# Diagonal tables of B for the second direction: from GpSimd products to DMA through an image in DRAM

## The diff under test

A DRAM tensor d_img of 128 rows has the layout of D1. SyncE fills it with zeros from a zero tile, then, once B of direction 1 is there, writes its values onto the diagonals with two DMAs (one per half of the tokens, 57 partitions x 32 floats each, one float at a time in DRAM), and then fetches the four groups into D1. ScalarE writes B of direction 1 in the order q, b, n to suit. The two fetches of C for direction 1 are put before and after the first table's. GpSimd's four spreads of direction 1 are gone, and it clears the zero tile at the start.

```diff
+IMG = T // 2 * B * STATES
...
-POOL_AT = (5, 6, 11, 15)
...
+        blank = sb("blank", [128, HALF * B * STATES])
...
+        def img_diagonal(h):
+
+            row = GROUPS * IMG
+            return bass.AP(d_img.tensor, 64 * h * row, [[row + 1, HALF], [HALF, GROUPS * B * STATES]])
...
-            for d in range(2):
+            def c_store(d):
                 sp.wait_ge(s["rows%d" % d], 1)
                 sp.dma_start(c_rows[d].rearrange("n (x c) -> n x c", c=HALF), rows[NS:2 * NS, d, :, 0:HALF])\
                   .then_inc(s["c_out"], 16)
+
+            def c_fetch(d, k):
+                n0, n1 = ((0, STATES), (STATES, NS))[k]
                 sp.wait_ge(s["c_out"], 16 * (d + 1))
-                for k, (n0, n1) in enumerate(((0, STATES), (STATES, NS))):
-                    sp.dma_start(cbc[:, d, n0:n1, :],
-                                 c_rows[d:d + 1, n0:n1, :].to_broadcast([128, n1 - n0, NT]))\
-                      .then_inc(s["c_in%d" % (2 * d + k)], 16)
+                sp.dma_start(cbc[:, d, n0:n1, :], c_rows[d:d + 1, n0:n1, :].to_broadcast([128, n1 - n0, NT]))\
+                  .then_inc(s["c_in%d" % (2 * d + k)], 16)
+
+            def img_fetch(q):
+                sp.wait_ge(s["cells"], 32)
+                sp.dma_start(D1[:, q * IMG:(q + 1) * IMG], d_img[:, q * IMG:(q + 1) * IMG]).then_inc(s["d1_%d" % q], 16)
+
+            c_store(0)
+            c_fetch(0, 0)
+            c_fetch(0, 1)
+            sp.wait_ge(s["blank"], 1)
+            sp.dma_start(d_img.rearrange("p (q n) -> p q n", q=GROUPS),
+                         blank[:].rearrange("p (o n) -> p o n", o=1).to_broadcast([128, GROUPS, IMG]))\
+              .then_inc(s["img"], 16)
+            c_store(1)
+            sp.wait_ge(s["img"], 16)
+            sp.wait_ge(s["bT1"], 1)
+            for h in range(2):
+                sp.dma_start(img_diagonal(h), bT[64 * h:64 * h + HALF, 1, :], allow_slow_non_contiguous=True)\
+                  .then_inc(s["cells"], 16)
+            c_fetch(1, 0)
+            img_fetch(0)
+            c_fetch(1, 1)
+            for q in range(1, GROUPS):
+                img_fetch(q)
...
+            gp.memset(blank[:], 0.0).then_inc(s["blank"], 1)
+            gp.wait_ge(s["blank"], 1)
...
-                if k // 2 in POOL_AT:
-                    gp.wait_ge(s["bT1"], 1)
-                    spread(1, POOL_AT.index(k // 2))
...
-                    ac.activation(bT[:, 1, :], bank(TURN, 128, B * NS), ACT.Copy).then_inc(s["bT1"], 1)
+                    ac.activation(bT[:, 1, :].rearrange("p (q b n) -> p b q n", q=GROUPS, b=B),
+                                  bank(TURN, 128, B * NS).rearrange("p (b q n) -> p b q n", q=GROUPS, b=B), ACT.Copy)\
+                      .then_inc(s["bT1"], 1)
...
-                        pe.wait_ge(s["D1"], q + 1)
+                        pe.wait_ge(s["d1_%d" % q], 16)
...
+    d_img = nc.dram_tensor("d_img", (128, GROUPS * IMG), _mybir.dt.float32, kind="Internal").ap()
```

More of the change, by code:

```diff
@@ L68, in fusion_block @@
 def fusion_block(nc, pat_in, wtok_in, c96_in, txt_in, win_in, c128_in, wdt_in, wout_in, wqk_in, wv_in, wp_in, wg2_in,
-                 qc_in, mask_in, back_in, out, c_rows):
+                 qc_in, mask_in, back_in, out, c_rows, d_img):
     ctx = ExitStack()
@@ L248, in fusion_block @@
                  "ld_txt ld_win ld_winz ld_128 ld_wdt ld_wout ld_tail const zero_col ones cen tap warm minus eye "
-                 "patch tok mean cenM cenA sqA varA varT lnT rstdT rstdA inp xinc conv conv2 diagc0 diagc1 cv1 xcs xp rows0 rows1 "
-                 "c_out c_in0 c_in1 c_in2 c_in3 negA0 negA bt bT0 bT1 D0 D1 turn dT0 dT1 dT2 dTd dx skip "
+                 "blank img cells d1_0 d1_1 d1_2 d1_3 patch tok mean cenM cenA sqA varA varT lnT rstdT rstdA inp xinc conv conv2 diagc0 diagc1 cv1 xcs xp rows0 rows1 "
+                 "c_out c_in0 c_in1 c_in2 c_in3 negA0 negA bt bT0 bT1 D0 turn dT0 dT1 dT2 dTd dx skip "
                  "attz dtp xabs xexp xlog w s1 s2 dtv dtuv bu bu_half dA hs hc hc_last ysum ysum_last yturn tail yg0 yg1 ygT back0 back1 zp zs "
@@ L341, in _, with spread @@
             gp.tensor_tensor(y, y, bt(tap[:, 1, :])[:, :, 1:T], ALU.add).then_inc(s["tap"], 1)
-            def spread(d, q):
-                b_cols = bT[:, d, :].rearrange("p (b n o) -> p b n o", b=B, o=1)
-                gp.tensor_tensor(diag_b(d)[:, q], eye[:].rearrange("p (x y c) -> p x y c", x=1, y=1)
+            def spread(q):
+                b_cols = bT[:, 0, :].rearrange("p (b n o) -> p b n o", b=B, o=1)
+                gp.tensor_tensor(diag_b(0)[:, q], eye[:].rearrange("p (x y c) -> p x y c", x=1, y=1)
                                  .to_broadcast([128, B, STATES, HALF]),
                                  b_cols[:, :, q * STATES:(q + 1) * STATES, :].to_broadcast([128, B, STATES, HALF]),
-                                 ALU.mult).then_inc(s["D%d" % d], 1)
+                                 ALU.mult).then_inc(s["D0"], 1)
             gp.wait_ge(s["eye"], 1)
@@ L352, in _ @@
             gp.wait_ge(s["dtuv"], 1)
-            spread(0, 0)
+            spread(0)
             def weigh(k, n):
@@ L366, in _ @@
                     gp.wait_ge(s["dtuv"], DK)
-                    spread(0, 1 + SPREAD0.index(k // 2))
+                    spread(1 + SPREAD0.index(k // 2))
                 d, q, _, _ = unit_of(k)
@@ L1325 @@
     c_rows = nc.dram_tensor("c_rows", (2, NS, NT), _mybir.dt.float32, kind="Internal").ap()
-    fusion_block(nc, *args, out, c_rows)
+    d_img = nc.dram_tensor("d_img", (128, GROUPS * IMG), _mybir.dt.float32, kind="Internal").ap()
+    fusion_block(nc, *args, out, c_rows, d_img)
     r = _run(nc, per_core, core_ids=list(range(CORES)))
```

## What the kernel has to compute

```python
def _selective_scan(u, dt, A, B, C, D):        # u, dt: b d l;  B, C: b n l, n = 16 states
    def step(h, inp):
        u_t, dt_t, B_t, C_t = inp
        dA = jnp.exp(dt_t[..., None] * A)
        h = h * dA + dt_t[..., None] * B_t[:, None, :] * u_t[..., None]
        y = jnp.einsum('bdn,bn->bd', h, C_t)
        return (h, y)
...
out = out_f + out_r[:, :, ::-1]
```

## The kernel as it stood

| | |
|---|---|
| median of 3 runs | 107.58 us (106.96 to 108.39) |
| profiled execution, its own time | 108.18 us |
| its span (slowest core), all cores | 106.4 us, 104.1 to 106.4 us |
| busy: PE, DVE, ACT, POOL | 91.1, 78.1, 73.9, 64.9 us |
| granted TensorE clock | 1.00 (0.998 on one core) |
| scans on DVE | 48, 49.3 us |
| products with C on POOL | 25 instructions, 45.2 us |
| `spread` on POOL | 8, 7.7 us |
| DMA | 3420 packets, 7.05 MB |

### Its profile

One profiled execution on the slowest core, in us unless ns is written; L12 is line 12 of the kernel. 1 busy time (PEld: TensorE's weight loads), 2 busy tenths in 40 slices (PEclk: granted clock), 3 DMA queues, 4 the chain that ended last, 5 costly groups with the idle time before them and its releaser, 6 DMA issues.

```text
span 106.4 us, 2315 instructions; the slowest of 8 cores (104.1 to 106.4 us)
## 1 busy us (share of the span) xinstructions
PE 91.1 (86%) x856; PEld 64.1 (60%) x856; DVE 78.1 (73%) x131; ACT 73.9 (69%) x182; POOL 64.9 (61%) x63
## 2 busy tenths in 40 slices
PE   5959999988989899989898688868987899998850
PEld 1356894754566666765656557645754597666650
DVE  0002189799999976899999999989999831689520
ACT  4000777799999989999997999999930106938510
POOL 7500894130899999977666999999999500400000
PEclk9999999999999999999999999999999999999999
DMA  2899850106870000788000000000000000000011
GB/s 76 167 260 267 174 122 24 31 0 122 280 307 0 0 6 6 99 229 374 9 0 0 6 0 0 0 6 0 0 0 6 0 0 0 6 0 0 0 41 35
DMA packets 3420, 7.05 MB, mean 66 GB/s; under 512 B 1248, under 2 KB 2275, under 8 KB 3152
## 3 DMA queue, kind: packets, MB, share of 16 engines
q1 hardware_dynamic: 3296, 6.81, 23.9%
q10 hardware_dynamic: 112, 0.09, 0.3%
HBM read 6.68 MB, written 0.21 MB: 65 GB/s over the span
## 4 chain that ended last, share of the span: by engine, by line
PE 50%; DVE 22%; issue 8%; POOL 8%; DMA 6%; ACT 2%; SPq 1%; DVEq 1%; POOLq 0%
PE ps L866 48%; DVE hs L705 11%; POOL hc L360 7%; DMA early<-in_wtok 6%; DVE dt L736 2%; DVE spr L729 1%; DVE prob L845 1%; POOL D L345 1%; DVE ps L636 1%; PE ps L932 1%; DVE nmax L816 1%; DVE zT L753 1%; DVE dtu L740 1%; PE ps L1146 0%; PE ps L1218 0%
## 5 line engine op out<-in xcount | busy, mean ns | idle before, releaser
L705 DVE TENSOR_TENSOR_SCAN hs<-dA,ps 128x456 f32<-128x456 f32 x48 | 49.3, 1084 | 2.2 <-PE ps L866 1.5
L360 POOL TENSOR_TENSOR hc<-hs,cbc 128x912 f32<-128x912 f32 (+1 forms) x25 | 45.2, 1832 | 4.5 <-DVE dtu L740 3.1
L413 ACT ACTIVATE dA<-dt,negA 128x226 f32<-128x226 f32 x96 | 37.3, 473 | 1.0 <-DVE dt L736 0.9
L866 PE MATMUL ps<-D,early 57*128 57x228 f32 x192 | 30.4, 394 | 3.4 <-DVE hs L705 2.5
L866 PE MATMUL ps<-c,hc 64*114 64x64 f32 (+1 forms) x360 | 21.0, 226 | 3.4 <-POOL hc L360 2.9
L866 PEld LDWEIGHTS ps<-c,hc 64*114 64x114 f32 (+1 forms) x360 | 17.1, 132 | 10.9 <-POOL hc L360 7.1
L866 PEld LDWEIGHTS ps<-D,early 57*128 57x128 f32 x192 | 14.6, 186 | 8.0 <-DVE hs L705 4.9
L345 POOL TENSOR_TENSOR D<-eye,bT 128x456 f32<-128x456 f32 x8 | 7.7, 962 | 6.6 <-DVE dtu L687 6.6
L866 PE MATMUL ps<-warm 128*128 128x512 bf16 (+1 forms) x34 | 9.0, 389 | 1.3 <-POOL warm L296 1.3
L319 POOL TENSOR_TENSOR D<-c 128x512 f32<-128x512 f32 (+1 forms) x4 | 3.6, 930 | 6.7 <-DMA c<-in_c 6.7
L443 ACT ACTIVATE sq<-cenA 96x228 f32<-96x228 f32 x2 | 0.7, 385 | 8.9 <-DVE cenA L618 8.9
(11 more groups left out here) (171 smaller groups left out, 133.1 us busy)
## 6 DMA issues: line engine op xcount, KB each, us to landing
cbc<-c_rows SPq DMA_DIRECT2D x2, 1368.0 KB, 9.5
cbc<-c_rows SPq DMA_DIRECT2D x2, 456.0 KB, 5.8
early<-in_wtok SPq DMA_DIRECT2D x2, 288.0 KB, 4.6
win<-in_win SPq DMA_DIRECT2D x2, 288.0 KB, 6.9
wqk<-in_wqk SPq DMA_DIRECT2D x1, 312.0 KB
wout<-in_wout SPq DMA_DIRECT2D x1, 288.0 KB, 7.3
c<-in_c SPq DMA_DIRECT2D x1, 262.0 KB, 6.8
early<-in_pat SPq DMA_DIRECT2D x1, 216.0 KB, 2.9
```

The source lines that it names most:

```text
L360: gp.tensor_tensor(o.rearrange("p (b n t) -> p b n t", b=n, t=T), x.rearrange("p (b n t) -> p b n t", b=n, t=T), c, ALU.mult).then_inc(s[" ...
L413: ac.activation(dst[:, n, :, lo:hi], bt(dt[:, d, i, :])[:, :, lo:hi], ACT.Exp, scale=negA[:, d, i, q * STATES + n:q * STATES + n + 1]).the ...
L705: ve.tensor_tensor_scan(o, a, b_, 0.0, op0=ALU.mult, op1=ALU.add).then_inc(s["hs"], 1)
L866: return pe.matmul(o, w, x, start=start, stop=stop, **kw)
```

## Expected

The prediction took VectorE to set the pace in the recurrence. From 107.6 us it took 0.5 for lighter GpSimd work and added 10 (scan 24 8 us late, 2 for the C fetch and second table): 117 us, range 106.5 to 137.

## Timing with the edit

Run time went up by 9.8%.

The kernel takes 118.11 us (median of 4, 117.71 to 118.27) for 107.52 before (median of 4): a ratio of 1.098, 95% interval 1.091 to 1.106. It is 10.6 us slower. The profiled execution took 117.71 us, its span is 115.9 us.

A forecast was written before the change was run, and what follows sets the result against it.

The forecast's parts named there:

- VectorE bounds the second direction, so less work on GpSimd gives back only 0.5 us: Recurrence of direction 1: VectorE scans almost without gaps, so taking 1.9 us off GpSimd returns about 0.5 us.
- the two spreads at 41.6 and 44.4 us, which it had counted as free: Two of GpSimd's four removed spreads, said to come before waits on VectorE; only the other two, 0.95 and 0.97 us, counted.
- The scatters take 18 us and land at 61 us: Writes of B's values (the cells) into DRAM: 1,216 packets on each of three engines, 18 us plus 1.5 us to start.
- The price of 15 ns a packet: Cost of one small packet, read from the store of C rows: 80 packets took 3.7% of 16 engines over 2 us.
- The cost is three engines instead of 16: Scatters over 57 partitions (3 x 19) were expected on three engines, 18 us; over 16 engines 3.4 us and nothing late.
- were the scatters spread over all 16 engines, everything would land by 50 us and the time would be 107 us: The other side of the forecast: scatters on all engines; 107 us, or 105 if VectorE's gaps around 40 us also closed.
- The first table lands 3 us after the cells, at 64 us: Fetch of the first 228 KB table, after B's values (the cells) reach DRAM at 61 us: there at 64 us.
- Scan 24, the first of the second direction, starts at 65 us, 8 us late: VectorE's first scan of direction 1, at 56.95 us before, follows the table at 65 us; TensorE wants it at about 56.
- The large fetch of C and the second table cost 2 us more: Large C fetch queues behind the cells, second table behind it: there at about 73 us, wanted by the scans at 71.
- the other risk named: A 4-byte write into DRAM may cost several times the 15 ns of a 228-byte one, giving 130 us and more.

## Looking back

### Why the prediction was right in outcome, and which of its terms were off

The kernel takes 118.1 us where 117 (106.5 to 137) was forecast. The main cause is the one named: B of the second direction is written onto the diagonals one float at a time, as 3,648 packets of 4 bytes into DRAM. They take 15.7 us from issue to landing, and TensorE's first product with a table starts 10.3 us later than before. With the same transfers but 114 packets of 128 bytes the kernel took 106.29 us. Several steps behind the sum were off, and that the total came so near is in part luck. Term by term:

- **VectorE bounds the second direction, so less work on GpSimd gives back only 0.5 us.** Right in kind, but mis-sized. With only the packets made few, so that the tables were on time, the kernel was 1.1 us faster than before (106.29 and 107.36 us, ratio 0.986, interval 0.979 to 0.994). VectorE's own stretch, from its operation over 128 x 684 at 47 us to zT at the end of the recurrence, shrank by 2.0 us on every core. Why the kernel's time fell by less is not shown. The gap of 0.46 us in the scans closed, as forecast, and 0.5 us of shorter waits between scans went too. What the prediction missed is that VectorE's other operations ran longer beside GpSimd's products: 1.14 us instead of 0.84 over 128 x 684, 0.87 instead of 0.53 for one dt, 1.94 instead of 1.47 for the last two products. Two of these lie behind the two spreads at 41.6 and 44.4 us, which it had counted as free.
- **The scatters take 18 us and land at 61 us.** Right in kind, too long: 15.7 us, landing at 57.1 us. The price of 15 ns a packet came from a store of 228-byte packets, and three engines were to work on one packet each. The 4-byte packets took 22 ns each, but 5.6 were in flight on average, which gives 259 packets a microsecond. The two errors largely cancel.
- **The cost is three engines instead of 16.** Half right, and here a step of the prediction failed: "were the scatters spread over all 16 engines, everything would land by 50 us and the time would be 107 us". Issued as 48 and 9 partitions in place of 57, the same packets took 12.9 us on the slowest core (9.8 to 12.9 us on the eight) and the kernel 114.18 us. The 4-byte packets had then gone by 48 us, but they were reported as landed only at 53.6 us. The statement is true only of SBUF as the target: there 57 partitions took 9.3 us (112.57 us), and 48 and 9 took 4.6 us (106.37 us). The Trainium skill, "DMA: Bandwidth & Descriptors", section "Why a DMA increments its semaphore by 16 and not by 1", says that a transfer uses the largest number of engines up to 16 that divides the slowest dimension of both its sides, which is three for 57. The traces agree in kind: a load over 97 partitions kept 6.8% of 16 engines busy, which is one, and the share rose from 35% with 57 partitions to 90% between 43 and 45 us with 48 and 9. But 35% is 5.6 of 16 and not three; more engines or several packets at a time on one would both give that, and the traces don't name engines. The Trainium skill, "DMA: Bandwidth & Descriptors", section "Why small descriptors are slow (HBM only)", puts the penalty on DRAM alone. The 22 ns into DRAM against 9.0 ns into SBUF agree in direction; but 3,648 packets into SBUF still took 9.3 us, where 114 into DRAM took 2.1 us.
- **The first table lands 3 us after the cells, at 64 us.** Its fetch took 6.05 us, as it stood behind the fetch of C, which SyncE had got rid of only after 7.09 us. It landed at 63.15 us, since the cells had come 3.9 us earlier than forecast. With C ahead of the scatters the table's fetch took 3.77 us, but the kernel 120.03 us.
- **Scan 24, the first of the second direction, starts at 65 us, 8 us late.** It started at 69.06 us, 12.1 us late, and here a second step failed. The prediction had TensorE want the table at about 56 us and let the scan follow the table by 1 us. In the kernel before, TensorE's first product with the table starts at 52.98 us and the scan 4.0 us after it. So a table at 63.15 us is 10.3 us late. The other 1.8 us are the restart, which the prediction left out: TensorE idled 10.3 us, its granted clock fell from 1.00 to 0.50 (2.4 to 1.2 GHz), and the first products of the block and the gate's product behind them took 1.13 + 2.90 us instead of 0.66 + 1.55.
- **The large fetch of C and the second table cost 2 us more.** Missed: the scans ran on without a gap. The fetch of C was issued at 57.5 us and landed 9.4 us later, before scan 24 had even started.

The sum came out within 1.1 us because these errors cancel: 8 + 2 - 0.5 = 9.5 us was forecast, and 12.1 - 1.4 = 10.7 us is what the traces show up to zT. That a 4-byte write into DRAM would cost several times the 228-byte one was the other risk named. With 64-byte packets in the same number the scatters took longer still (19.6 us, kernel 122.83 us), so being small is not by itself the penalty.

Open: why DRAM takes these packets so slowly. That the eight cores write at the same time is a possible reason, but no run had fewer cores writing.

### What to carry to other kernels

Count the contiguous runs of a transfer before its bytes: 14 KB in 3,648 runs took 15.7 us, the same floats in 114 runs 2.1 us. Look at what stands behind such a transfer in the queue, and at what idles meanwhile: the stall of 10.3 us cost 12.1 us. Take the time at which a result is wanted from the row of the engine that wants it, here TensorE's at 53 us, and not from the scan that follows 4 us later. And when work is taken from an engine that does not set the pace, deadline and latency of what replaces it count for more than the work saved: here 3.8 us of GpSimd were worth 1.1 us of the kernel's time, 2.0 us of VectorE's.

### What the runs showed of the hardware

- 4-byte packets: 22 ns each into DRAM with 5.6 in flight, and 9.0 ns each into SBUF with 4.4 in flight, both over 57 partitions.
- A packet that has gone had not landed yet. With 48 and 9 partitions into DRAM the last 4-byte packet had gone by 48 us and the landing came at 53.6 us, and 3.6 KB packets behind them took 1.6 us each instead of 0.4.
- Issuing is not free while thousands of small packets are under way: 5.73 us for two scatters, then 7.09 us for the next, ordinary fetch. With 48 and 9 partitions the four issues took 2.53 us.
- TensorE idle from 53 us had a granted clock of 0.50 from 55 us on, and still 0.50 in the slice from 67 us, though work had begun at 63.28 us.
- VectorE's scalar_tensor_tensor over 128 x 684 took 1.14 us before, when GpSimd's product had 0.4 us left to run, and 0.84 us now, with GpSimd idle; scans took 1084 ns in both kernels. The Trainium skill, "SBUF — State Buffer", section "Who interferes with whom", says that VectorE operations with two inputs in SBUF contend with GpSimd's reads, one waiting for the other; the 0.3 us more beside the 0.4 us left agree.
